# Last stage of a four-stage vision kernel: the row mix as eight 32 by 32 products, the column sums in four column groups

## The diff under test

The row mix of a step becomes eight products of 32 rows by 32 columns, each with the weights `xrow` of one channel: for the first 256 pixels partition block q goes to output block q in bank 0, for the last 256 pixels to the neighbouring output block (q with its lowest bit turned) in bank 1. `xstat` and the work of GpSimd that built it are gone. Both banks now hold one step, so that a mix waits for the product of the step before it. To match, the y coordinates of the second half of the pixels are spread in the turned order (`sel_xy` has a third set of weights). The column sums of group t go to output partitions 32t to 32t + 3, bank 2 for the first half and bank 3 for the second, as two products per step of 256 pixels (`bmask` and the turned `bmask_x`); the residual is put there by eight products of 4 columns, where there were two of 16. The sums of the first half's four steps run together behind mix 4, those of steps 4, 5 and 6 behind mix 7, and that of step 7 last. The output leaves in eight stores of 4 channels each, four of the first half and three of the second from SyncE and the last from ScalarE. A few semaphores are merged.

```diff
-        yout = cv(HALF)
+        yout = cv(2, HALF)
...
-        xstat = cv(CGRP, QUADS, C)
...
-        colsel = cv(2 * MINE - QUADS)
-        sel_whole = cv(2, P)
+        sel_whole = cv(3, P)
...
+        SUMS = {3: (0, 1, 2, 3), 6: (4, 5, 6), 7: (7,)}
...
             for h in range(2):
                 eng.wait_ge(S(f"yout{h}"), 1)
-                eng.dma_start(out.rearrange("c (a e n) -> c e a n", a=2, e=2)[:, h], yout[C * h:C * h + MINE, :].rearrange("c (a n) -> c a n", a=2)).then_inc(S("stored"), 16)
-            eng.wait_ge(S("stored"), 32)
+                for t in range(CGRP - h):
+                    eng.dma_start(out.rearrange("c (a e n) -> c e a n", a=2, e=2)[QUADS * t:QUADS * t + QUADS, h],
+                                  yout[C * t:C * t + QUADS, h].rearrange("c (a n) -> c a n", a=2)).then_inc(S("stored"), 16)
+            eng.wait_ge(S("stored"), 16 * 2 * CGRP)
...
                 for q in range(2):
                     for side in range(2):
-                        last = mm(ps[:, 4 + 2 * (n % 2) + q, TQ * side:TQ * side + TQ], sel[rows, side],
+                        last = mm(ps[:, 4 + 2 * (n % 2) + q, TQ * side:TQ * side + TQ], sel[rows, side if q else 2 * side],
...
             def mix_rows(n):
                 h, t = STEPS[n]
-                pe.wait_ge(S("xstat"), t + 1)
+                pe.wait_ge(S("xrow"), 1)
+                pe.wait_ge(S("coord"), 2)
                 pe.wait_ge(S("nhat"), n + 1)
-                past(pe, "prod", n - 1)
-                mm(ps[:, n % 2, :], xstat[:, t].rearrange("p q i -> p (q i)"), nhat[:, n % NHAT, 1]).then_inc(S("rowmix"), 1)
-
-            def sum_columns(t):
-
-                for h in range(2):
-                    n = STEPS.index((h, t))
-                    o = ps[C * h:C * h + MINE, 2, :]
-                    pe.wait_ge(S("prod"), n + 1)
-                    at = MINE - QUADS - QUADS * t
-                    mm(o, colsel[:, at:at + MINE], prod[:, n], start=False, stop=(t == CGRP - 1), skip_group_check=True).then_inc(S("colsum"), 1)
+                past(pe, "prod", n)
+                for side in range(2):
+                    for q in range(QUADS):
+                        cols = slice(TQ * side, TQ * side + TQ)
+                        last = mm(ps[quad(q ^ side), side, 0:TQ], xrow[quad(q), :, QUADS * t + q], nhat[quad(q), n % NHAT, 1, cols])
+                last.then_inc(S("rowmix"), 1)
+
+            def sum_columns(n):
+
+                h, t = STEPS[n]
+                pe.wait_ge(S("prod"), n + 1)
+                for side, mask in enumerate((bmask, bmask_x)):
+                    last = mm(ps[C * t:C * t + QUADS, 2 + h, TQ * side:TQ * side + TQ], mask, prod[:, n, TQ * side:TQ * side + TQ],
+                              start=False, stop=True, skip_group_check=True)
+                last.then_inc(S("colsum"), 1)
 
 
             pe.wait_ge(S("x3"), 2)
             for h in range(2):
-                mm(ps[C * h:C * h + MINE, 2, :], ident[0:C, 0:MINE], x3r[0:C].rearrange("p (a e n) -> p e a n", a=2, e=2)[:, h],
-                   stop=False, skip_group_check=True)
-            pe.wait_ge(S("colsel"), 1)
+                for t in range(CGRP):
+                    at = C * h + QUADS * t
+                    mm(ps[C * t:C * t + QUADS, 2 + h, :], ident[quad(h), at:at + QUADS], x3r[quad(h)].rearrange("p (a e n) -> p e a n", a=2, e=2)[:, h],
+                       stop=False, skip_group_check=True)
             for n in range(1, NSTEP + 3):
 
                 if n < NSTEP and n != CGRP:
@@ -863,8 +869,9 @@
                 if n == CGRP:
                     spread_xy(n)
 
-                if n >= 3 and STEPS[n - 3][0] == 1:
-                    sum_columns(STEPS[n - 3][1])
+                if n - 3 in SUMS:
+                    for one in SUMS[n - 3]:
+                        sum_columns(one)
...
-                tt(prod[:, n], ps[:, n % 2, :], nhat[:, n % NHAT, 0], ALU.mult).then_inc(S("prod"), 1)
+                mixed = ps[:, 0:2, 0:TQ]
+                tt(prod[:, n].rearrange("p (s n) -> p s n", s=2), mixed, nhat[:, n % NHAT, 0].rearrange("p (s n) -> p s n", s=2), ALU.mult).then_inc(S("prod"), 1)
...
-            ve.tensor_copy(yout[C:C + MINE, :], ps[C:C + MINE, 2, :]).then_inc(S("yout1"), 1)
+            ve.tensor_copy(yout[:, 1], ps[:, 3, :]).then_inc(S("yout1"), 1)
...
-            ac.wait_ge(S("colsum"), NSTEP - 1)
-            ac.activation(yout[0:MINE, :], ps[0:MINE, 2, :], ACT.Copy).then_inc(S("yout0"), 1)
+            ac.wait_ge(S("colsum"), CGRP)
+            ac.activation(yout[:, 0], ps[:, 2, :], ACT.Copy).then_inc(S("yout0"), 1)
+            ac.wait_ge(S("yout1"), 1)
+            ac.dma_start(out.rearrange("c (a e n) -> c e a n", a=2, e=2)[QUADS * (CGRP - 1):QUADS * CGRP, 1],
+                         yout[C * (CGRP - 1):C * (CGRP - 1) + QUADS, 1].rearrange("c (a n) -> c a n", a=2)).then_inc(S("stored"), 16)
...
-            own(gp.memset(colsel, 0.0))
-            own.sync()
             gp.wait_ge(S("ld_conv"), LD_CONV)
-            gp.tensor_copy(sel_whole[WHOLE], sel_xy[WHOLE, 0]).then_inc(S("sel_whole"), 1)
-            gp.wait_ge(S("sel_whole"), 1)
-            gp.memset(image, 0.0).then_inc(S("image_cleared"), 1)
-            own.sync()
-            gp.tensor_copy(colsel[:, MINE - QUADS:MINE], bmask).then_inc(S("colsel"), 1)
-            gp.wait_ge(S("colsel"), 1)
-            gp.wait_ge(S("xrow"), 1)
-            for t in range(CGRP):
-                tt(xstat[:, t], xrow[:, :, QUADS * t:QUADS * t + QUADS].rearrange("p i q -> p q i"),
-                   bmask.unsqueeze(2).to_broadcast([P, QUADS, C]), ALU.mult).then_inc(S("xstat"), 1)
+            gp.tensor_copy(sel_whole[WHOLE], sel_xy[WHOLE, 0]).then_inc(S("tail_ready"), 1)
+            gp.wait_ge(S("tail_ready"), 1)
+            gp.memset(image, 0.0).then_inc(S("tail_ready"), 1)
+            own.sync()
...
+        "bmask": q[:, None] == np.arange(QUADS)[None, :], "bmask_x": q[:, None] == (np.arange(QUADS) ^ 1)[None, :],
```

More of the change, by code:

```diff
@@ L72 @@
 CST = {}
-for _name, _n in (("ident", P), ("chan", P), ("rep", QUADS * P), ("bmask", QUADS), ("qs", 2), ("nrow", 1)):
+for _name, _n in (("ident", P), ("chan", P), ("rep", QUADS * P), ("bmask", QUADS), ("bmask_x", QUADS), ("qs", 2), ("nrow", 1)):
     CST[_name] = (sum(v[1] for v in CST.values()), _n)
@@ L130, in build @@
         ident, chan, rep, bmask = (const(n) for n in ("ident", "chan", "rep", "bmask"))
-        nrow = const("nrow")
+        nrow, bmask_x = const("nrow"), const("bmask_x")
         mean_of = sb("mean_of", [P, P])
@@ L159, in build @@
         b_conv = sb("b_conv", [XY_ROWS, 1])
-        sel_xy = sb("sel_xy", [XY_ROWS, CGRP, 2, P], BF16)
+        sel_xy = sb("sel_xy", [XY_ROWS, CGRP, 3, P], BF16)
         grid = sb("grid", [XY_ROWS, T])
@@ L389, in _ @@
             eng.dma_start(grid[:], d["grid"]).then_inc(S("ld_conv"), 16)
-            eng.dma_start(sel_xy[:].bitcast(U16), d["sel_xy"].rearrange("p (t q m) -> p t q m", t=CGRP, q=2)).then_inc(S("ld_conv"), 16)
+            eng.dma_start(sel_xy[:].bitcast(U16), d["sel_xy"].rearrange("p (t q m) -> p t q m", t=CGRP, q=3)).then_inc(S("ld_conv"), 16)
             eng.wait_ge(S("tap"), 3)
@@ L665, in _ @@
             pe.wait_ge(S("w_step"), 1)
-            pe.wait_ge(S("w_diag"), 1)
-            pe.wait_ge(S("pads"), 1)
+            pe.wait_ge(S("conv_ready"), 2)
             keep_busy(2, 3)
@@ L813, in spread_xy @@
                 if n == 0:
-                    pe.wait_ge(S("sel_whole"), 1)
+                    pe.wait_ge(S("tail_ready"), 1)
                     pe.wait_ge(S("coord"), 1)
@@ L1048, in normalize @@
                 for h in range(2):
-                    ve.bn_stats(small[:, 96 + 6 * h:102 + 6 * h], parts(h)).then_inc(S(f"sums{i}"), 1)
-                ve.wait_ge(S(f"sums{i}"), 2)
+                    ve.bn_stats(small[:, 96 + 6 * h:102 + 6 * h], parts(h)).then_inc(S("sums"), 1)
+                ve.wait_ge(S("sums"), 2 * (i - 1))
                 own(ve.bn_aggr(small[:, 128:130], small[:, 96:108]))
@@ L1097, in _ @@
             ve.tensor_copy(xs[0:DI, LP + HALF:], ps[0:DI, 1, LP:2 * LP]).then_inc(S("halo_copied"), 1)
-            ve.wait_ge(S("pads"), 1)
+            ve.wait_ge(S("conv_ready"), 1)
             ve.wait_ge(S("x_copied"), 1)
@@ L1187, in _ @@
             ve.tensor_scalar(small[:, 133:134], mean, rstd, -1.0, ALU.mult, ALU.mult).then_inc(S("shift"), 1)
-            ve.wait_ge(S("image_cleared"), 1)
+            ve.wait_ge(S("tail_ready"), 2)
             ve.wait_ge(S("x3"), 2)
@@ L1454, in _ @@
                 ac.wait_ge(S("mamba"), 2)
-                ac.wait_ge(S("sums3"), h + 1)
+                ac.wait_ge(S("sums"), h + 3)
                 ac.activation(x3r[:, half(h)], ps[:, 2 + h, :], ACT.Copy).then_inc(S("x3"), 1)
@@ L1461, in _ @@
             ac.wait_ge(S("shift"), 1)
-            ac.wait_ge(S("image_cleared"), 1)
+            ac.wait_ge(S("tail_ready"), 2)
             for rows in IMAGE_ROWS:
@@ L1530, in _ @@
```

(29 more changed lines are left out.)

## What the kernel has to compute

```python
x = x + _L0_conv_ref(_gn(x), ...)   # deformable convolution
x = x + _L1_conv_ref(_gn(x), ...)   # neighbourhood attention
x = x + _L2_conv_ref(_gn(x), ...)   # selective scan in three directions
x = x + _L3_conv_ref(_gn(x), W, b)  # sampling at learned offsets

def _L3_conv_ref(x, W, b):
    ...
    mapped = vals_t + (vals_b - vals_t) * f1
    return mapped.reshape(bsz, c, h, w).transpose(0, 2, 3, 1)
```

## Baseline

| | before |
|---|---|
| time, median of 3 runs | 245.19 us (245.05 to 246.1) |
| the profiled execution: time / span of its slowest core | 245.8 us / 244.0 us |
| spans of the 8 cores | 241.3 to 244.0 us |
| busy share: TensorE / VectorE / ScalarE / GpSimd | 81% / 79% / 58% / 52% |
| chain that ended last, by engine | TensorE 39%, VectorE 30%, issue 18%, ScalarE 7% |

### One profiled run, no edit

The page is one execution under the profiler, slowest core; times in us unless marked ns, Lnnn a source line. Parts: engine busy times, 40 slices in busy tenths (PEclk is TensorE's granted clock), DMA queues, the critical chain, the costliest instruction groups (busy, mean ns, idle before and its releaser), DMA issues.

```text
span 244.0 us, 3216 instructions; the slowest of 8 cores (241.3 to 244.0 us)
## 1 busy us (share of the span) xinstructions
PE 197.9 (81%) x1103; PEld 129.4 (53%) x1103; DVE 192.9 (79%) x282; ACT 141.1 (58%) x238; POOL 127.1 (52%) x91
## 2 busy tenths in 40 slices
PE   5999984578899999986695465458997879999893
PEld 4887762466456674226263343234764559754320
DVE  3569999534887347789999999999987998685972
ACT  2099600029689535597689577677545873435840
POOL 6239687502576400032999999967656575211000
PEclk9999999989999998997569999996559799999999
DMA  5787000000000000000360340000000000000000
GB/s 126 130 232 201 3 0 1 8 0 4 0 3 1 4 0 0 3 0 21 86 152 0 76 100 0 0 0 0 4 1 0 0 0 3 0 0 0 3 0 11
DMA packets 7597, 7.15 MB, mean 29 GB/s; under 512 B 4660, under 2 KB 5752, under 8 KB 7448
## 3 DMA queue, kind: packets, MB, share of 16 engines
q1 hardware_dynamic: 7432, 6.88, 12.2%
q10 hardware_dynamic: 144, 0.01, 0.1%
HBM read 4.20 MB, written 0.07 MB: 17 GB/s over the span
## 4 chain that ended last, share of the span: by engine, by line
PE 39%; DVE 30%; issue 18%; ACT 7%; SPq 2%; DMA 1%; POOL 1%; DVEq 0%; ACTq 0%; POOLq 0%
PE ps L433 37%; DVE arena L874 10%; DVE ps L874 10%; DVE arena L1158 2%; PE ps L579 2%; DMA arena<-in_wdef 1%; ACT arena L1343 1%; ACT arena L1320 1%; SPq L369 1%; DVE arena L1090 1%; DVE arena L1134 1%; POOL arena L1501 1%; ACT arena L1373 1%; SPq L374 1%; DVE arena L1092 1%
## 5 line engine op out<-in xcount | busy, mean ns | idle before, releaser
L1498 POOL TENSOR_TENSOR arena<-arena 128x512 f32<-128x512 f32 (+4 forms) x64 | 112.5, 1766 | 79.7 <-DVE arena L1113 22.1
L433 PE MATMUL ps<-arena 128*32 128x128 f32 (+5 forms) x366 | 65.2, 385 | 7.7 <-DVE arena L874 4.7
L1158 DVE TENSOR_TENSOR_SCAN arena<-arena,ps 128x1024 f32<-128x1024 f32 x23 | 52.6, 2287 | 3.9 <-ACT arena L1432 0.7
L433 PE MATMUL ps<-arena,sel_bc 96*128 96x512 bf16 x96 | 32.0, 460 | 26.3 <-DVE arena L1158 19.8
L433 PEld LDWEIGHTS ps<-arena 128*128 128x128 f32 (+4 forms) x366 | 37.9, 158 | 27.3 <-issue 12.8
L433 PEld LDWEIGHTS ps<-cst,arena 128*128 128x128 f32 (+1 forms) x248 | 33.3, 169 | 8.1 <-issue 4.5
L433 PE MATMUL ps<-cst,arena 128*128 128x128 f32 (+2 forms) x248 | 37.2, 304 | 0.0
L1432 ACT ACTIVATE arena<-arena,a_neg 128x1024 f32<-128x1024 f32 x24 | 27.6, 1149 | 14.9 <-DVE arena L1158 12.6
L874 DVE TENSOR_TENSOR ps<-arena,ps 128x1024 f32<-128x1024 f32 (+1 forms) x27 | 31.9, 1180 | 0.7 <-PE ps L433 0.5
L433 PE MATMUL ps<-mean_of 128*128 128x128 f32 x156 | 27.0, 336 | 4.6 <-issue 2.7
L1437 ACT ACTIVATE arena<-ps 128x1024 f32<-128x1024 f32 x24 | 24.6, 1023 | 9.6 <-PE ps L433 9.5
(11 more groups left out here) (160 smaller groups left out, 207.6 us busy)
## 6 DMA issues: line engine op xcount, KB each, us to landing
arena<-arena SPq DMA_DIRECT2D x10, 256.0 KB, 4.0
arena<-in_bias SPq DMA_DIRECT2D x1, 1280.0 KB, 8.6
cst<-in_cst SPq DMA_DIRECT2D x1, 387.5 KB, 4.7
sel_bc<-in_sel_bc SPq DMA_DIRECT2D x1, 384.0 KB
grid<-in_grid SPq DMA_DIRECT2D x1, 384.0 KB, 6.4
arena<-in_woff SPq DMA_DIRECT2D x4, 72.0 KB, 3.2
xh<-in_xh SPq DMA_DIRECT2D x1, 192.0 KB, 2.7
sel_xy<-in_sel_xy SPq DMA_DIRECT2D x1, 192.0 KB, 6.9
```

What stands on the lines that cost most here:

```text
L433: return pe.matmul(o, l, r, start=start, stop=stop, **k)
L1158: ve.tensor_tensor_scan(states, decay, add, 0.0, ALU.mult, ALU.add).then_inc(S("scan"), 1)
L1498: return gp.tensor_tensor(o, a, b, op)
```

## Forecast, written ahead of the run

TensorE's order was taken to set the end, with mixes now waiting for products: +1.7 us to the end of the sums, +0.7 for stores, together +2.4, less 0.4 for overlap, giving 247.2 us, range 244.0 to 250.0.

## Measured

Slower: a run takes 1.5% more time than it did.

| | before | after |
|---|---|---|
| time, median | 245.64 us (245.05 to 246.73, 4 runs) | 249.37 us (249.17 to 250.16, 4 runs) |
| ratio to before, with its 95% interval | | 1.0146 (1.0114 to 1.0178) |
| the profiled execution: time / span of its slowest core | 245.8 / 244.0 us | 250.16 / 248.3 us |
| start of the residual's products to start of the last copy, 8 cores | 17.27 us on every core | 19.82 to 20.23 us on seven cores, 22.38 on one |
| start of the last copy to the end, 8 cores | 3.7 us on every core | 4.4 us on every core |

It is 2.66 us longer on the median core (19.93 - 17.27), and the end is 0.7 us longer.

What follows compares the result with a forecast made beforehand.

Steps and rivals of the forecast that it cites:

- The wait: Row mix: may start only when the product before it is done; mix 3 slips 0.5 us, from 230.19 to 230.68.
- the overlap of eight blocks: TensorE's blocks: 0.4 us taken off the +2.4 us, since eight blocks may overlap more than four.
- The duration of a mix: New mix of 16 instructions of 256 pixels: some 1.0 to 1.2 us, no less than now, with blocks overlapping about threefold.
- a step: Steps after mix 3 slips: mix 1.1, product 0.7, handovers 0.1, so 1.9 us each.
- The strongest rival: All eight blocks run at once: mix 0.45 us, group of sums 0.5, time 244.0 us; faster by over 0.5% given 0.15.
- The sums of the first half: Column sums now behind mix 4: hold up spread 7 and mix 5 by 1 us more, mix 5 starting near 235.4.
- The stores: End of kernel: three stores issue in a row on SyncE, 0.66 us each, where one did before: +0.7 us.
- The sum: Whole kernel: +1.7 us to the end of the sums and +0.7 of stores, together +2.4, less 0.4.

## Review

### Why the prediction was right in its direction, and where its steps missed

The main cause: a row mix that fills both banks of its buffer has to wait for the product of the step before it, and VectorE comes to that product late. The kernel before, with this wait as its only change, took 1.0169 (1.0122 to 1.0215) times its time, as much as the whole change (1.0146, 1.0114 to 1.0178); the changed kernel without the wait, its mix made of four blocks over all pixels into banks that alternate, took 1.005 (1.002 to 1.008).

- **The wait.** The prediction said that the wait would slow the steps, and this held. Its start was placed wrongly: it was expected to bite first at mix 3, by 0.5 us, from the rows of one product and one mix. It bit at mixes 1 and 2, which idled TensorE for 1.32 and 1.10 us. In VectorE's order product 0 stands behind the hats of step 1 and a subtraction of the coordinates, and before the change mix 1 had started 0.37 us ahead of it (226.64 against 227.01 us). The first of the two waits by itself held up nothing: product 1 started 5.80 us behind the residual's products, and 5.77 us before. The second did: the spreads behind mix 2 started 7.67 us behind them instead of 6.28. With the wait alone the steps of the kernel before, from the residual's products to the last copy, grew from 17.27 to 20.00 us at full clock; for the whole change the prediction had +1.7 us there, less 0.4 for the overlap of eight blocks, and 2.66 us were measured.
- **The buffer.** Half of the columns of either bank stayed free, and no run here put the next mix there. The Trainium skill, page "PSUM — Partial Sum Buffer", section "PSUM bank collisions raise a hardware error", says that a TensorE write and a VectorE read of one bank and the same 32 partitions at once raise an error even at other columns. By that rule the free columns were no way out of the wait.
- **The duration of a mix** was sized wrongly: 1.0 to 1.2 us were expected, from rows of the kernel before in which four blocks overlap about threefold; it was 0.70 us at full clock. Sixteen instructions of 256 pixels in 0.70 us are 44 ns each, against 245 ns on a single row block: eight blocks overlap 5.6-fold. The Trainium skill, page "TensorEngine Tiling (Array Packing)", section "Theoretical Speedup", gives up to 4 times where one dimension is at most 32 and up to 16 times with both; the traces agree that two small dimensions give more than one, 5.6 against 3.3 (245 against 75 ns).
- **The clock** was not in the sum. Around the idle waits at mixes 1 and 2 the granted clock fell from 1.00 to 0.50 (2.4 to 1.2 GHz) on every core, on two of them before the second wait began, and stood there for 6.8 to 6.9 us, on one core for 10.2; a mix then took 1.12 us, the size that the prediction had for it, but for another reason. Where a step was forecast at 1.9 us, the products on the slowest core started 1.62 to 1.63 us apart at full clock at the end and up to 2.87 us apart at half clock. With products by zero weights in the four waits the clock stayed at 1.00, the steps took 18.70 instead of 19.93 us, and the time was 1.008 (1.0053 to 1.0107) times that of before. With nothing filled in, but two stores left out at the end, one core of eight happened to keep its clock through the same waits, and its steps took 18.57 us. The Trainium skill, page "TensorE: Matmul & The Clock Gate", section "What's actually happening", says that the default state is throttled and that activity releases the throttle; the traces agree, as the clock stayed at 1.00 on all eight cores once the four waits held work.
- **The strongest rival** was that all eight blocks run at once, with mixes of 0.45 us, and that the time is 244.0 us. The blocks did overlap well, and the time rose nevertheless: what the shorter mixes save, TensorE spends waiting for products (4.3 us in four waits, where before it waited once for hats, 0.7 us).
- **The sums of the first half**, expected to hold up mix 5 by 1 us, cost some 0.5 us: put one place later, the steps took 19.3 to 19.5 us on six cores instead of 19.93. The time showed no difference.
- **The stores** were sized rightly: +0.7 us forecast, from 3.7 to 4.4 us measured between the start of the last copy and the end. Seven stores leave from SyncE, three of them behind the last copy; without two of these the end was 3.3 to 3.4 us. The prediction counted one such store before the change; there were two, issued in a row behind the start of the copy (1.32 us), so that the +0.7 us stand for one store more in the row.
- **The sum.** Forecast were +2.0 us, measured +3.6 (0.0146 of 245.64). On the median core of the traces it is 0.3 us that stay when the banks alternate (17.57 - 17.27; not isolated), 1.13 us of wait (18.70 - 17.57, what the shorter mix gave back already taken off), 1.23 us of half clock and 0.7 us of stores: 3.36 us. The rest is within the interval (2.8 to 4.4 us); the slowest core can also carry a second fall of the clock (22.38 us of steps on one core). That the forecast came as near as it did is in part luck: the mix was taken 0.3 to 0.5 us too long, which made up for some of the 1.23 us of half clock that it left out.

### What to carry to other kernels

Before a faster form of one operation takes both halves of a double buffer, look in the consumer's order for the instruction that frees it: the wait can be as long as what stands ahead of that instruction, not only as long as the instruction. Here a mix that became 0.4 us shorter bought waits of over 1 us, and TensorE, idle in them, lost its clock on top. Work that filled the waits held the clock here, and a buffer in turn cost less yet: the steps took 17.57 us against 18.70.

### What the runs showed of the hardware

- The granted clock fell to half around waits of 1.32 and 1.10 us with a mix of 0.70 us between them, on two cores before the second began, on the others at its start or within it; from the residual's products to the last copy of the kernel before, where TensorE waited once for VectorE, 0.7 us, it stood at 1.00 on all cores.
- Where the clock falls varies from core to core in one execution: in the changed kernel one core lost it twice; with two stores fewer one of eight cores kept it through the same waits; in the kernel before with the wait alone, whose mixes take 1.10 us, it held on five of eight, fell behind the waits on one, and on two fell ahead of the first mix.
- Filling the first two waits only moved the fall: on seven of eight cores the clock then fell at the two later ones, 0.94 and 0.93 us long.
- Eight residual products of 32 rows by 4 columns and 512 pixels took 1.06 us, those of two products of 16 columns 1.03 us: the greater number of blocks cost 0.03 us there.
- Four products of 32 by 32 over 512 pixels took 1.09 us, as long as the one block-diagonal product (1.09 us); the same work as eight over 256 pixels took 0.70 us.
